# Expert stage of a one-core kernel: the normalisation's steps in another order on every engine, and ScalarE weighting tiles 6 to 12

**Profile.** The page is one execution under the profiler, slowest core; times in us unless marked ns, Lnnn a source line. Parts: engine busy times, 40 slices in busy tenths (PEclk is TensorE's granted clock), DMA queues, the critical chain, the costliest instruction groups (busy, mean ns, idle before and its releaser), DMA issues.

```text
span 1519.7 us, 30382 instructions
## 1 busy us (share of the span) xinstructions
PE 1351.9 (89%) x9344; PEld 1181.8 (78%) x9344; DVE 842.6 (55%) x1786; ACT 708.9 (47%) x2313; POOL 630.5 (41%) x752
## 2 busy tenths in 40 slices
PE   7899999999998999999999997777777777777777
PEld 5899999999998999999999995445555445555544
DVE  4788888555552222222222225667776667776666
ACT  5567766334342222220000004666666666667664
POOL 2566665000000000003444444666666666666666
PEclk9999999999999999999999997999999999999999
DMA  4111111000000000001121110000001000000001
GB/s 135 44 65 47 61 65 61 1 0 0 0 0 0 0 0 0 0 0 39 58 77 59 58 58 1 22 23 23 22 24 42 22 22 22 22 30 36 23 23 44
DMA packets 15372, 46.68 MB, mean 31 GB/s; under 512 B 2912, under 2 KB 2912, under 8 KB 15328
## 3 DMA queue, kind: packets, MB, share of 16 engines
q1 hardware_dynamic: 15184, 45.76, 8.5%
q10 hardware_dynamic: 144, 0.33, 0.1%
HBM read 31.33 MB, written 14.75 MB: 30 GB/s over the span
## 4 chain that ended last, share of the span: by engine, by line
PE 75%; DVE 11%; issue 7%; ACT 4%; DVEq 1%; POOL 1%; DMA 0%; ACTq 0%; POOLq 0%
PE twin L954 30%; PE twin L871 24%; PE twin L1010 8%; PE twin L1022 5%; DVE parts L733 3%; PE twin L991 3%; PE twin L977 2%; PE twin L862 2%; PE twin L856 2%; DVE scratch L793 1%; DVE stat L725 1%; DVE act_buf L801 1%; ACT more L506 1%; ACT late L506 1%; DVE late L793 1%
## 5 line engine op out<-in xcount | busy, mean ns | idle before, releaser
L954 PE MATMUL twin<-kbuf,late 128*128 128x136 f32 (+2 forms) x3940 | 458.1, 280 | 5.0 <-DVE kbuf L701 5.0
L954 PEld LDWEIGHTS twin<-kbuf,late 128*128 128x128 f32 x3940 | 457.9, 192 | 5.3 <-DVE kbuf L701 5.3
L871 PE MATMUL twin<-parts 128*128 128x384 f32 (+2 forms) x2070 | 393.8, 342 | 0.0
L871 PEld LDWEIGHTS twin<-parts 128*128 128x128 f32 x2070 | 372.5, 189 | 2.9 <-issue 2.5
L297 POOL TENSOR_TENSOR act_buf<-kbuf,x_in 128x144 f32 (+1 forms) x198 | 96.6, 488 | 564.7 <-DVE kbuf L707 564.7
L707 DVE SCALAR_TENSOR_TENSOR kbuf<-twin,act_buf 128x144 f32<-128x144 f32 x394 | 121.3, 308 | 337.1 <-PE twin L954 337.1
L1010 PE MATMUL twin<-em,parts 64*128 64x512 f32 x1404 | 228.7, 431 | 2.8 <-DVE scratch L793 2.8
L322 POOL TENSOR_TENSOR scratch<-scratch 128x512 f32<-128x512 f32 x126 | 160.8, 1276 | 112.4 <-ACT scratch L506 73.5
L473 ACT ACTIVATE x_in<-twin 128x384 f32<-128x384 f32 (+1 forms) x90 | 42.0, 467 | 336.0 <-PE twin L977 336.0
L793 DVE TENSOR_TENSOR scratch<-twin,scratch 128x512 f32<-128x512 f32 (+1 forms) x126 | 115.5, 917 | 95.0 <-PE twin L1010 91.1
L1010 PEld LDWEIGHTS twin<-em,parts 64*128 64x128 f32 x1404 | 115.1, 187 | 52.8 <-issue 38.9
(11 more groups left out here) (102 smaller groups left out, 1585.2 us busy)
## 6 DMA issues: line engine op xcount, KB each, us to landing
x_in<-x SPq DMA_DIRECT2D x36, 400.0 KB, 3.6
x_in<-x_col SPq DMA_DIRECT2D x20, 720.0 KB, 4.1
result<-act_buf SPq DMA_DIRECT2D x36, 400.0 KB, 2.8
scratch<-L_conv_w_d ACTq DMA_DIRECT2D x1, 320.0 KB, 4.7
scratch<-L_conv_w_u SPq DMA_DIRECT2D x1, 320.0 KB, 6.0
late<-L_conv_w_r SPq DMA_DIRECT2D x1, 320.0 KB, 6.3
late<-L_conv_w_l SPq DMA_DIRECT2D x1, 320.0 KB, 7.0
ew<-L_ffn_expert_w SPq DMA_DIRECT2D x2, 128.0 KB, 6.2
```

The costliest lines, as they stand in the source:

```text
L871: last = mm(acc[:, lo:hi], vw[:, k, wpart, si], carry[:, cpart, g, lo + s * BG:hi + s * BG], start=first and si == 0, stop=final and si == ...
L954: last = mm(banks[CONV[g]][:, lo * BG:hi * BG], hw[:, k, si], kbuf[:, g, lo + s:hi + s].rearrange("p j b -> p (j b)"), start=si == 0, stop ...
```

**Timings so far.**

| what | value |
|---|---|
| median of 3 runs | 1518.93 us |
| the profiled execution's own time | 1521.44 us |
| its span | 1519.7 us |
| granted TensorE clock, mean | 0.988 of full speed |
| PE busy | 1351.9 us (89%) |
| VectorE busy | 842.6 us (55%) |
| ScalarE busy | 708.9 us (47%) |
| GpSimd busy | 630.5 us (41%) |
| L991 (PE turns back): idle before it | 100.8 us, of which 97.1 ended by VectorE L733 |
| L793, 1024 columns / 512 columns, mean | 1220 ns / 690 ns |
| L506 (ScalarE, one of 8 pieces), mean | 340 ns |
| L733, L725, L491 with 384 columns, mean | 548 / 543 / 493 ns |
| L801 with 512 columns; one softmax step | 684 ns; 360 to 382 ns |
| L322 (GpSimd pair sum); L336 and L335 | 1276 ns; 829 and 268 ns |

**Computes.**

```python
# conv sweeps over rows and columns come first (stages that the change leaves alone)
x = x + conv_sweeps(_ln_c(x), w_d, w_u, w_r, w_l)
t = x.reshape(B, 64, H * W).transpose(0, 2, 1)        # tokens of 64 channels
n = (t - mean(t)) / sqrt(var(t) + 1e-05)              # normalisation, per token
probs = softmax(n @ router_w + router_b)              # 8 experts
top_p, top_i = top_k(probs, 2)
top_p = top_p / sum(top_p)
expert_out = einsum('bnd,edc->bnec', n, expert_w) + expert_b
t = t + einsum('bnk,bnkc->bnc', top_p, take(expert_out, top_i))
```

**Patch.**

`ACT_TILES` becomes tiles 6 to 12 (7 tiles in place of 8). The transposes back (L991) and their two evictions (L491, L733) of chunk c move from tile c+3 (the VectorE part from c+4) to tile c+5. On TensorE they come before the forward turning; on ScalarE the order within a tile becomes high part, copy, weighting, inverse deviation, the last one tile earlier; on VectorE the sum of squares comes before the weighting. The first nine softmax steps start a third of a tile to one tile step earlier.

```diff
-        ACT_TILES = (2, 4, 5, 6, 7, 8, 9, 10)
+        ACT_TILES = (6, 7, 8, 9, 10, 11, 12)
...
-        STEP_AT = [(7, 0), (7, 1), (7, 2), (8, 0), (8, 1), (8, 2), (9, 0), (9, 1), (9, 2), (10, 0), (10, 1), (10, 2),
+        STEP_AT = [(6, 2), (7, 0), (7, 1), (7, 2), (8, 0), (8, 1), (8, 2), (9, 0), (9, 2), (10, 0), (10, 1), (10, 2),
                    (11, 0), (11, 1), (11, 2), (12, 0), (12, 1)]
...
-                        if 2 <= p < NCK + 2:
-                            inv_std_tokens(now, 1 - slot, p - 2)
+                        if 5 <= p < NCK + 5:
+                            first_part(now, 1 - slot, p - 5)
+                        if p < NCK:
+                            copy_tokens(now, 1 - slot, p)
                     if p in ACT_TILES:
                         gate_odd(j, slot, p)
-                    if now is not None:
-                        if p < NCK:
-                            copy_tokens(now, 1 - slot, p)
-                        if 3 <= p < NCK + 3:
-                            first_part(now, 1 - slot, p - 3)
+                    if now is not None and 1 <= p < NCK + 1:
+                        inv_std_tokens(now, 1 - slot, p - 1)
...
                 for p in range(TILES):
+                    if now is not None and 1 <= p < NCK + 1:
+                        square_sums(now, 1 - slot, p - 1)
+                    gate_tile(j, slot, p)
+                    if now is not None and 5 <= p < NCK + 5:
+                        second_part(now, 1 - slot, p - 5)
                     for part in range(3):
-                        if part == 0:
-                            gate_tile(j, slot, p)
-                            if now is not None:
-                                if 1 <= p < NCK + 1:
-                                    square_sums(now, 1 - slot, p - 1)
-                                if 4 <= p < NCK + 4:
-                                    second_part(now, 1 - slot, p - 4)
                         if part == 2:
                             add_behind(j, p)
...
                     experts(j, slot, p)
                     if now is not None:
+                        if 5 <= p < NCK + 5:
+                            channels(now, 1 - slot, p - 5)
                         if p < NCK:
                             tokens(now, 1 - slot, p)
-                        if 3 <= p < NCK + 3:
-                            channels(now, 1 - slot, p - 3)
                     if p >= LAG:
                         sum_experts(j, slot, p - LAG)
```

**Effect.** The kernel now needs 7.3% less time.

| | before | after |
|---|---|---|
| median | 1518.93 us (1518.44 to 1519.48, 4 runs) | 1409.26 us (1407.74 to 1411.13, 4 runs) |
| ratio | | 0.9275, 95% interval 0.9262 to 0.9288 |
| span of the profiled execution | 1519.7 us | 1406.0 us |
| one region, the one shown below | 32.44 us | 25.99 us |
| TensorE idle before the turning back, ended by VectorE's low part | 97.1 us | 3.9 us |

The account below looks back on a forecast made before the run. VectorE was to become the tightest engine, about 28 us a region, bounding the gain at some 75 us. Tile times summed to 30.0 us against 32.44, 2.4 us less times 17, some 40 us: 1480 us, range 1462 to 1503.

Parts of the forecast that it names:

- the ring: In one tile, turning back waits for VectorE's low part behind that tile's weighting; TensorE stands 1.54 us; the change opens it.
- the slow tiles: Tiles 3 to 7 of a region, together some 16.7 us before, held up by the wait for VectorE's low part.
- tiles 0 to 3: Forecast with tile 4 at 2.27 us each, the time of a tile with experts, forward turning and sum.
- the sum over tiles: Region time added tile by tile: 11.4 + 2.9 + 10.0 + 5.7 = 30.0 us, 2.4 us less, times 17 some 40 us.
- tile 5: Claimed to go by VectorE: 1.22 + 0.55 + 0.27 + 0.68, about 2.9 us with gaps.
- tiles 6 to 9: By VectorE (0.69 + 0.55 + three steps of 0.38) or ScalarE (1.74 and 0.49): 2.3 to 2.6 us each.
- Tiles 11 and 12: With tile 10, forecast to rise to about 1.9 us, as ScalarE now weights 11 and 12 and VectorE carries steps there.
- VectorE's own work: About 28 us a region with gaps, making VectorE the tightest engine and bounding the gain at some 75 us.
- TensorE's own work: About 26 us of the 32.44 us region, the rest being waiting.
- The named way to a slower kernel: High part behind ScalarE's 1.74 us weighting keeps tiles 6 to 9 at 3.4 us: region about 35 us, kernel 1562 us.

**Why the prediction was right in direction and too small in size.**

The forecast was 1480 us, 1462 to 1503; the kernel took 1409.26. The direction and the main mechanism were right. The size was not: a gain of about 40 us was forecast and 109.7 us came. What failed is the step that added up the time of a region, tile by tile, from the engine with most to do in each.

**Main cause, as the runs show it.** In the kernel before, the turned-back tokens of all chunks go through one PSUM bank. Turning back a chunk therefore waited for VectorE's low part of the chunk before, that stood behind the weighting of the same tile, and that behind the tile's experts on TensorE: a ring through two engines, which closed within one tile. TensorE went idle some 1.35 to 1.55 us in each of four tiles of a region; 97.1 us of its idle time ended there, and 3.9 us after the change. The change takes the low part one tile ahead of the next chunk's turning back, which needs it. With the low part alone put a tile later again, all else changed, the kernel took 1486.68 us: 77.4 of the 109.7 us were gone, and TensorE waited 93.5 us for the low part. The other 32 us are not this wait. In that kernel TensorE's waits for ScalarE's copy and for VectorE's add to the residual, 13.6 and 24.4 us in the kernel before, are down to 0.6 and 1.1 us.

**It had to be opened on two engines.** The low part itself waits for ScalarE's high part. With only the moving done (a chunk's turning back and high part two tiles later, its low part one), the kernel before came to 1500.92 us; with the high part also put ahead of ScalarE's weighting, 1450.79 us. Put behind the weighting again in the changed kernel, it cost 31.5 us. And with ScalarE's old eight tiles put back the changed kernel took 1445.9 us, 36.6 more. The single costs (77.4 + 31.5 + 36.6) are more than the 109.7 us gained: they are several conditions of one overlap, not shares of it. With the turning back and its two evictions in their old places and all else changed, the kernel took 1554.27 us, 35 us more than the kernel before (one run); its regions at a granted clock of 1.00 took 31.85 us, 0.6 less than before, so that the loss is the lower clock of the others (0.77 to 0.90, up to 36.7 us).

**Right: the ring opens and the slow tiles fall.** The prediction had the low part ready ahead of the turning back that needs it, and so the wait gone from tiles 3 to 7, which held 16.74 us. They went to 9.83. Of the 6.9 us, 5.6 were that wait, in tiles 4 to 7. Tile 3 had another, 0.85 us for ScalarE's copy, which the prediction did not name and which the moving alone leaves in place (such waits were 13.6 us in all before, 12.3 with the moving alone, and gone after the change). Also right was that tiles 0 to 3 would go at about 2.27 us; tile 4, whose chunk has only one tile to turn forward, took 1.77.

**Wrong: the sum over tiles.** The prediction gave each tile the time of the engine that has most to do in it and added these up: 11.4 us for the first five tiles, 2.9 for tile 5, 10.0 for tiles 6 to 9, 5.7 for 10 to 12, in all 30.0. Measured were 10.83, 1.80, 7.96 and 5.40, in all 25.99. The 4.0 us too many, times 17, are 68 of the 71 us by which the forecast missed. Two things are in them.

The larger is that the tiles were given too much. From one weighting to the next VectorE took, waits included, 2.20, 1.94, 2.43, 2.16, 1.95, 1.70, 1.47 and 1.68 us in tiles 5 to 12. With the longest of VectorE's, ScalarE's and TensorE's times of each tile, read from the timeline after, the same sum comes to about 27.7 us. So 2.3 of the 4.0 us or more were sizes, an estimate from these rows. Tiles 6 to 9 were each given three softmax steps and hold 1, 3, 3 and 2 (of the 17 steps the first eight move a third of a tile forward, and the ninth stays where it was); tile 5 was charged with a sum of squares that VectorE does while it waits for that tile's experts.

The rest, 1.7 us at most, is the rule itself. TensorE does not wait for VectorE at each tile's end: the experts write two buffers in turn, so those of a tile need only the weighting of two tiles before. VectorE's rows in the timeline after show it using that (weightings of tiles 7, 8 and 9, the add of four tiles to the residual, and TensorE's sum of tile 8):

```profile
1210.69 0.68 DVE L792 TENSOR_TENSOR more<-twin,scratch 128x512 f32<-128x512 f32 x1
...
1213.12 0.68 DVE L792 TENSOR_TENSOR scratch<-twin,scratch 128x512 f32<-128x512 f32 x1
...
1215.28 0.68 DVE L792 TENSOR_TENSOR scratch<-twin,scratch 128x512 f32<-128x512 f32 x1
...
1216.36 0.68 DVE L800 TENSOR_TENSOR act_buf<-twin,act_buf 128x512 f32 x1
...
1217.18 0.63 PE L1019 MATMUL twin<-ident,scratch 128*128 128x128 f32 x4 [0.92 <-DVE act_buf L800]
```

VectorE takes 2.43 and 2.16 us for tiles 7 and 8, longer than TensorE's 1.80 and 1.94, and falls behind: its weighting of tile 9 starts 1.03 us after that tile's experts end (1214.25). TensorE waits once, 0.92 us at tile 10, for VectorE's add, as it did before the change (1.08 us). By tile 12 the weighting starts 0.22 us after the experts' end. Tiles 11 and 12 need not rise: they stayed at 1.48 us, though ScalarE now weights them too. An engine's lag in a heavy tile is paid back in a light one as long as it stays within what the buffers allow.

**Wrong: VectorE's own work.** It was put at about 28 us a region "with gaps", which bounded the gain at 75 us; the prediction shows no sum for it. It measured 23.4 us busy. The durations of VectorE's 44 rows in the region add up to 25.5 us, and where VectorE waits for nothing they do not lie end to end with gaps but overlap, by up to 0.1 us (below). TensorE's own work, put at about 26 us, was 24.7 before and 24.6 after. TensorE and not VectorE stayed the fullest engine; its work was the bound that the region in fact came near, and the prediction named it and then did not use it.

**The named way to a slower kernel did not happen, but it was a real one.** The fear was that the high part would stand on ScalarE behind 1.74 us of weighting in tiles 6 to 9, for a kernel of 1562 us. In the change it stands ahead of its own tile's weighting, and that of the tile before is done by the time the chunk is turned back (ScalarE's weighting of tile 6 ends at 1211.06, the turning back of tile 7 at 1210.98, and its high part starts at 1211.01). VectorE waited 7.4 us in all for it, 5.1 of them before the first experts. Where it was put behind, the loss was 31.5 us in the changed kernel. With it behind, the old tiles and the old orders of the rest, over four fifths of the gain stayed out.

**What to carry to other kernels.**

In a software pipeline on engines that each keep their program's order, look for a ring that closes inside one iteration: engine A's step needs engine B's step, which stands in B's order behind work that needs A's previous step of the same iteration. Moving one of them by an iteration opens it, but check every engine on the ring, as the next one in it (here ScalarE's high part) closes it again. Once it is open, the largest total of any one engine over the whole period, plus the few waits that the buffers force, came closer (here 24.6 us of TensorE and about 1.1 us of waits, for 25.99) than adding up each tile's slowest engine (here 27.7). Both are read from one kernel after the fact, and either is only as good as the contents of each tile, which are to be counted from the new program, step by step. And look at the granted clock of each region before a loss is put down to the order: in one kernel here it was the whole loss.

**What the runs showed of the hardware.**

Instructions of VectorE that wait for nothing start before the record of the one ahead has ended. In the timeline of the kernel after, VectorE's rows:

```profile
1213.71 0.55 DVE L732 SCALAR_TENSOR_TENSOR parts<-twin,parts 128x384 fp32r<-128x384 f32 x1
1214.18 0.37 DVE L752 TENSOR_REDUCE twin<-scratch 128x26 f32<-128x208 f32 x1
1214.58 0.37 DVE L753 TENSOR_TENSOR scratch<-rank_w,twin 128x208 f32<-128x208 f32 x1
```

The first ends at 1214.26 and the second starts at 1214.18, 0.08 us before; the third, which needs the second's result, starts 0.03 us after it. The Trainium skill (Perfetto Trace Analysis, Optimizing Scalar/DVE Operations) says that part of the profiled latency of such an instruction overlaps with the next one; the trace agrees in direction, with 0.08 us here.

The granted clock of TensorE can turn a wait into a second loss. With the turning back in its old places in the changed kernel, TensorE waited 111.6 us for the low part and the mean clock was 0.939; regions at a clock of 0.77 took 36.7 us, with TensorE busy 29.8 us, and regions of the same kernel at 1.00 took 31.85, with 24.5 us. The Trainium skill (TensorE: Matmul & The Clock Gate, Part 1) says that the gate sets the clock by how busy the engine has been of late; the rows agree in that it fell in the kernel that stood longest. The total alone does not decide it. With the low part a tile later TensorE waited 93.5 us for it and the mean clock was 0.992. In the kernel with the moving and the high part ahead of the weighting that wait was 9.6 us, and three regions ran at 0.94. The kernel before, whose TensorE is busy 24.7 of 32.5 us, ran all regions after the first at 1.00, while the kernel with the old places, with the same work in 31.85 us, did so in three of 15. What does decide was not tried.
